# Contiguous picks, a later gate and weights made elsewhere in a convolution, state-space and attention kernel

**Profiler page.** How to read it: one execution, slowest core, us unless ns; L and a number is a source line. 1 busy time by engine, 2 the same in 40 slices (tenths; PEclk the granted TensorE clock), 3 DMA queues, 4 the chain that set the end, 5 groups by cost and what they waited for, 6 DMA issues and landing times.

```text
span 345.4 us, 5943 instructions
## 1 busy us (share of the span) xinstructions
PE 277.1 (80%) x2370; PEld 160.6 (46%) x2370; DVE 244.0 (71%) x190; ACT 219.1 (63%) x326; POOL 172.6 (50%) x103
## 2 busy tenths in 40 slices
PE   8887999998884445696787697579787998788983
PEld 3345777774530001344643393237556753236630
DVE  1179999961489999999499949997799513115731
ACT  1065777764579999999599968997656201435441
POOL 1515000000628999999599977997699400000000
PEclk9998999999996555868576855976589599999999
DMA  6200000000030000000000000000000000000001
GB/s 195 78 2 0 2 0 2 2 4 0 2 83 9 0 0 1 2 2 1 0 2 2 2 0 0 2 3 1 2 2 2 0 2 0 12 18 0 0 0 30
DMA packets 2506, 4.00 MB, mean 12 GB/s; under 512 B 687, under 2 KB 1712, under 8 KB 2480
## 3 DMA queue, kind: packets, MB, share of 16 engines
q1 hardware_dynamic: 2216, 3.45, 3.4%
q10 hardware_dynamic: 264, 0.20, 0.2%
HBM read 2.59 MB, written 0.26 MB: 8 GB/s over the span
## 4 chain that ended last, share of the span: by engine, by line
PE 46%; issue 20%; DVE 14%; POOL 9%; ACT 4%; DMA 4%; SPq 0%; DVEq 0%; ACTq 0%; POOLq 0%
PE ps L983 9%; POOL pool L443 9%; PE ps L1120 8%; DVE pool L768 6%; PE ps L993 5%; PE ps L1087 3%; PE ps L917 2%; DVE pool L274 2%; DMA pool<-x_dram 2%; PE ps L1127 2%; PE ps L1228 2%; PE ps L1297 2%; PE ps L1031 2%; ACT pool L558 1%; PE ps L1065 1%
## 5 line engine op out<-in xcount | busy, mean ns | idle before, releaser
L768 DVE TENSOR_TENSOR_SCAN pool<-ps,pool 128x1024 f32<-128x1024 f32 x63 | 143.4, 2286 | 2.9 <-POOL pool L443 1.3
L443 POOL TENSOR_TENSOR pool<-pool 128x1024 f32<-128x1024 f32 x58 | 134.8, 2350 | 17.6 <-ACT pool L558 15.4
L1087 PE MATMUL ps<-pool,picks 96*128 96x512 bf16 x120 | 52.2, 530 | 41.5 <-DVE pool L768 41.5
L564 ACT ACTIVATE ps<-ps,a_cols 128x1020 f32<-128x1020 f32 x64 | 69.4, 1085 | 10.3 <-DVE pool L745 8.4
L558 ACT ACTIVATE pool<-ps 128x1024 f32<-128x1024 f32 x58 | 59.2, 1021 | 17.2 <-PE ps L1087 15.5
L505 ACT ACTIVATE pool<-ps 128x1024 f32<-128x1024 f32 x36 | 35.0, 1021 | 16.4 <-PE ps L983 16.4
L1109 PE MATMUL ps<-pool 128*32 128x112 f32 x1024 | 44.2, 316 | 1.2 <-ACT pool L544 1.2
L274 DVE TENSOR_TENSOR pool<-pool 128x2048 f32<-128x2048 f32 x18 | 42.6, 2404 | 1.6 <-ACT pool L486 1.2
L1109 PEld LDWEIGHTS ps<-pool 128*32 128x32 f32 x1024 | 31.8, 132 | 25.0 <-issue 23.6
L1087 PEld LDWEIGHTS ps<-pool,picks 96*128 96x128 bf16 x120 | 8.8, 115 | 66.8 <-DVE pool L768 66.0
L983 PE MATMUL ps<-cst,pool 128*128 128x128 f32 x288 | 36.7, 281 | 3.1 <-DVE pool L274 2.1
(11 more groups left out here) (165 smaller groups left out, 263.9 us busy)
## 6 DMA issues: line engine op xcount, KB each, us to landing
pool<-ssm_w_dram SPq DMA_DIRECT2D x1, 896.0 KB, 8.8
pool<-pool SPq DMA_DIRECT2D x12, 64.0 KB, 2.0
pool<-offset_w_dram SPq DMA_DIRECT2D x1, 576.0 KB, 6.6
cst<-const_dram SPq DMA_DIRECT2D x1, 426.0 KB, 7.2
pool<-x_dram SPq DMA_DIRECT2D x2, 128.0 KB
pool<-conv_w_dram SPq DMA_DIRECT2D x1, 144.0 KB, 7.1
pool<-w_up_dram SPq DMA_DIRECT2D x2, 64.5 KB
out_dram<-pool SPq DMA_DIRECT2D x1, 128.0 KB
```

Source lines behind the costliest of these rows:

```text
L443: pool_e.tensor_tensor(dbx[e % 3], bx, delta_wide[n % 2], ALU.mult).then_inc(pool_dbx_ready, 1)
L564: act.activation(decay[:, :, 1:HW], decay[:, :, 1:HW], ACT.Exp, scale=a_cols[:, PER * g + j:PER * g + j + 1]).then_inc(da_ready, 1)
L768: dve.tensor_tensor_scan(state[e % RING], slot(e), dbx[e % 3], 0.0, ALU.mult, ALU.add)\
L1087: ins = pe.matmul(slot(e)[:, column_half(c)], picks[:, j * 128:(j + 1) * 128], stack[0:96, g * SEQ + c * BANK:g * SEQ + (c + 1) * BANK], s ...
```

**Old kernel.**

| | us |
|---|---|
| median of 3 runs (lowest, highest) | 345.2 (344.88, 347.12) |
| profiled execution, its time | 347.23 |
| its span | 345.4 |
| TensorE busy | 277.1 (80%) |
| VectorE busy | 244.0 (71%) |
| ScalarE busy | 219.1 (63%) |
| GpSimd busy | 172.6 (50%) |

**Computes.**

```python
x = x + _L0_conv_ref(_gn(x), offset_w, offset_b, weight, bias)       # x is (8, 32, 16, 16)
t = _to_tokens(x)                                                    # (8, 256, 32)
t = t + _L1_attn_ref(_ln_t(t), W_in, W_delta, W_B, W_C, W_out, A, D)
t = t + _L1_ffn_ref(_ln_t(t), w1, b1, w2, b2, wq, wk, wv, wo, attn_mask, ffn_mask)
x = _from_tokens(t, x)

def _L1_attn_ref(x, W_in, W_delta, W_B, W_C, W_out, A, D):           # a selective scan
    xs, z = jnp.split(x @ W_in, 2, axis=-1)                          # 64 inner channels each
    delta, Bv, Cv = xs @ W_delta, xs @ W_B, xs @ W_C
    deltaA = jnp.exp(jnp.einsum('bld,dn->bldn', delta, A))           # d: 64 channels, n: 64 states
    deltaB = jnp.einsum('bld,bln->bldn', delta, Bv)
    def step(state, inp):
        dA_i, dB_i, x_i, C_i = inp
        state = dA_i * state + dB_i * x_i[:, None, :]
        return state, jnp.einsum('bdn,bn->bd', state, C_i)
    ...
    y = jnp.moveaxis(ys, 0, 1) * jax.nn.silu(z)
    return y @ W_out
```

**Patch.** Six edits. `crossed` is laid out by place first (word i*128 + the channel's column), so that a pick's weights are 128 words in a row; ScalarE's copy writes in that order. `pick` takes a range of places and is called for four at a time, behind the spreads of the steps 10 to 13 of a batch; the cross matmuls are spread over nine steps, and the chunks use the banks the other way round. The gate comes behind scans 28, 42 and 56 in place of 26, 40 and 54. GpSimd zeroes `c_placed` and `crossed` before it makes the mix weights, both behind the first layer norm, and `out_rows` gets a place of its own. VectorE makes the product of channels 7, 21, 35 and 49 too. In the tail the products of channels 56 to 59 are added up before the picks of the last batch, and the mix of the first three batches follows these, in bank 1 in place of bank 4.

```diff
         def on_pool(e):
-            return 2 <= e < DI - 4
+            return 2 <= e < DI - 4 and e % BATCH != 7
...
         def cross_upto(b, i):
             if b < BATCHES - 1:
-                return min(32 * CHUNKS, 32 * CHUNKS * (i + 1) // 11)
+                return min(32 * CHUNKS, 32 * CHUNKS * (i + 1) // 9)
...
+            pool_e.wait_ge(ln_out, 1)
+            pool_e.memset(c_placed, 0.0).then_inc(cross_zeroed, 1)
+            pool_e.memset(crossed, 0.0).then_inc(cross_zeroed, 1)
+
             pool_e.wait_ge(rows_ready, 1)
             pool_e.wait_ge(blocks_ready, 1)
             pool_e.tensor_tensor(w_mix[:, :].rearrange("p (b m c) -> p b m c", b=BATCHES, c=C),
...
-            pool_e.wait_ge(ln_out, 1)
-            pool_e.memset(c_placed, 0.0).then_inc(cross_zeroed, 1)
-            pool_e.memset(crossed, 0.0).then_inc(cross_zeroed, 1)
...
-                to = crossed[:, pair * SEQ:(pair + 1) * SEQ].rearrange("p (s q n) -> p s q n", s=2, q=PAIRS)
-                act.activation(to[:, side, :, 0:BATCH * STEP],
-                               bank(k % 2)[:, 0:PAIRS * BATCH * STEP].rearrange("p (q n) -> p q n", q=PAIRS),
+                to = crossed[:, pair * SEQ:(pair + 1) * SEQ].rearrange("p (i s q c) -> p s q c i", i=STEP, s=2, q=PAIRS)
+                act.activation(to[:, side, :, 0:BATCH, :],
+                               bank((k + 1) % 2)[:, 0:PAIRS * BATCH * STEP].rearrange("p (q c i) -> p q c i", q=PAIRS, i=STEP),
                                ACT.Copy).then_inc(cross_copied, 1)
...
-                if e >= BATCH + 12 and (e - 12) % BATCH == 0 and (e - 12) // BATCH <= BATCHES - 1:
-                    gate_batch((e - 12) // BATCH - 1)
+                if e >= 2 * BATCH and e % BATCH == 0:
+                    gate_batch(e // BATCH - 2)
...
-                    if k == 0 and b:
+                    if k == 1 and b:
                         pe.wait_ge(batch_gated, b)
...
-            def pick(b, pair):
-                pe.wait_ge(cross_copied, CHUNKS * b + 3 + pair)
-                mine = crossed[:, pair * SEQ:(pair + 1) * SEQ].rearrange("p (m i) -> p m i", i=STEP)
-                for i in range(STEP):
+            def pick(b, pair, places):
+                pe.wait_ge(cross_copied, CHUNKS * b + CHUNKS)
+                for i in places:
+                    at = (pair * STEP + i) * 128
                     ins = pe.matmul(bank(0)[:, pair * 128:(pair + 1) * 128].rearrange("p (x i) -> p x i", i=STEP)[:, :, i],
-                                    mine[:, :, i], ident.rearrange("p (x i) -> p x i", i=STEP)[:, :, i],
+                                    crossed[:, at:at + 128], ident.rearrange("p (x i) -> p x i", i=STEP)[:, :, i],
                                     start=True, stop=True)
...
-                    if b < BATCHES - 1 and 11 <= i <= 12:
-                        pick(b, i - 11)
+                    if b < BATCHES - 1 and i >= 10:
+                        pair, two = divmod(i - 10, 2)
+                        pick(b, pair, range(STEP // 2 * two, STEP // 2 * (two + 1)))
...
-            for pair in range(2):
-                pick(BATCHES - 1, pair)
             pe.wait_ge(chosen_ready, 2)
             pe.matmul(bank(3)[:, 0:HW], zero_bf[:, 0:128], zero_bf[:, 0:HW], start=True, stop=False)
             for e in range(LAST, DI - 2):
+                if e == DI - 4:
+                    for pair in range(2):
+                        pick(BATCHES - 1, pair, range(STEP))
+                    pe.matmul(bank(1), zero_bf[:, 0:128], zero_bf[:, :], start=True, stop=False)
+                    for b in range(BATCHES - 1):
+                        mix_batch(b)
                 pe.wait_ge(prod_ready, e - LAST + 1)
...
-            pe.wait_ge(scanned, DI - 1)
-            pe.matmul(bank(4), zero_bf[:, 0:128], zero_bf[:, :], start=True, stop=False)
-            for b in range(BATCHES - 1):
-                mix_batch(b)
```

15 lines of the change are left out of this document (8 added, 7 removed).

**Forecast.** It took VectorE's pace to bound the 64 scans and TensorE's the sampling and tail. Scans 6.8, start 2.8 and tail 2.5 us won sum to 12.1: 333.1 us against the median of 345.2, range 328.5 to 340.

**Outcome.** Change in run time: -3.0%.

The changed kernel takes 336.1 us (median of 4, 334.6 to 336.7), the kernel before in the same comparison 346.2 (344.9 to 347.7): a ratio of 0.970, 95% interval 0.964 to 0.976. That is 10 us faster, inside the range and 3 us above the forecast. The profiled execution took 334.6 us with a span of 332.8, against 347.2 and 345.4 before. It is the fastest of its four, and the one before was above its median, so the two traces differ by 12.6 us where the medians differ by 10.

The account below looks back on a forecast made before the run.

Parts of the forecast that it names:

- ScalarE's copy: ScalarE's copy into `crossed`, writing words 512 bytes apart: no change from 0.54 us; upper bound 1.25 us, 6 us lost.
- What bounds the kernel: The 64 scans run at VectorE's pace, 2.32 us apart; sampling and tail at TensorE's; gate waits total 13.9 us.
- Contiguous picks: TensorE's picks with contiguous weights: 0.13 us a pass at full clock, 0.17 at half, instead of 0.223.
- The rival that the picks stay as dear: Picks stay at 0.223 us a pass because their PSUM place, one word in eight, costs: 339.8 us, chance 0.12.
- Gate later: VectorE's gate in the scans, two scans later: its waits for the picks go, 13.3 us won.
- Denser cross matmuls: Cross matmuls in 9 steps, not 11: 13 half-clock steps cost 0.15 us each, 2.0 us lost; bounds 0 and 6.5.
- Extra products: One more scan input per batch made on VectorE: 4 x 1.1 us, 4.5 us lost; bounds 4.0 and 6.0.
- The prediction's own rule: Dearer ScalarE copy in the scans: 0.1 us absorbed, each microsecond more delays the next scan by one, over 12 copies.
- Weights moved: Start: mix weights made later on GpSimd; 1.75 us from gaps and 1.3 from TensorE's clock, 3.1 us won.
- The 0.3 us for the new place: GpSimd's memsets and weights at the new place, where VectorE has two contending instructions: 0.3 us lost, between 0 and 1.
- The tail: Add_late partly before picks and mix: 5.0 us won at full clock, less 2.5 for falling clock: 2.5 won; bounds 1.0, 5.0.
- The rival on the other side: ScalarE's copy so dear it holds the chain: change loses from 1.65 us on; 351.7 us at 2.2; chance 0.04.

Follow-up runs that it names:

- e6: Changed kernel with ScalarE's copy written place by place and without VectorE's extra products: 328.0 us, ratio 0.951 to the kernel before.
- e4: Changed kernel, same layout of `crossed`, but ScalarE's copy goes place by place, writing runs of 14 words: 333.8 us, ratio 0.960 to the kernel before.
- e1: Changed kernel with `crossed` laid out as before, so picks read every eighth word again: 339.2 us, ratio 0.980 to the kernel before.
- e9: Changed kernel with the layout of before (strided picks) and without VectorE's extra products: 335.5 us, ratio 0.969 to the kernel before.
- e8: Changed kernel with the copy place by place, no extra products, and cross matmuls over ten steps instead of nine: 327.9 us, ratio 0.946.
- e2: Changed kernel without VectorE's products for channels 7, 21, 35 and 49: 332.3 us, ratio 0.961 to the kernel before.
- e3: Changed kernel with GpSimd's mix weights made early again, ahead of the memsets: 340.6 us, ratio 0.985 to the kernel before.
- e7: Kernel before with the new layout alone, copy place by place and contiguous picks in eights: 337.4 us, ratio 0.977.
- e10: Changed kernel run again, unaltered: 336.0 us from two executions.
- e5: Changed kernel with the tail's order of before, last picks first, contiguous picks kept: 343.0 us, ratio 0.990 to the kernel before.

**Why the prediction was right, point by point.**

The total lies in the range, but in part by luck. The prediction named three signs that would show it wrong, and two of them came true: ScalarE's copy took 0.949 us (over 0.7), and the pick's pass 0.216 us in 11 of the 12 groups in the scans (over 0.2). The third, a clock of 0.5 all through the scans, did not: 10 of the 27 groups of cross matmuls ran at about 0.5, the others wholly or mostly at full clock. In the profiled execution the sum was hit because the scans' shortfall met a tail and a start that came out well, in part by chance. The scans can be added up from the runs:

| | forecast | measured | from |
|---|---|---|---|
| waits at the gates | 13.3 won | 13.3 won | before: 4.5 + 4.4 + 4.4 |
| denser cross matmuls, and all else in the schedule | 2.0 lost | 1.1 lost | e6 against before without these waits, 150.1 - 149.0 |
| extra products | 4.5 lost | 4.7 lost | e4 against e6 |
| ScalarE's copy | 0 | 3.6 lost | changed against e4 |
| sum | 6.8 won | 3.9 won | changed against before |

**What bounds the kernel.** Right: with the waits at the gate gone, the scans run near their own pace, and a relief anywhere else doesn't show unless it lies in the chain spread, copy, product, scan.

**Contiguous picks.** The step "I take 0.13 at full and 0.17 at half clock" was a little high at one end and low at the other: 0.117 and 0.216 us a pass. The 0.223 a pass of before was misread. The chain of the earlier trace rows lists the group from 161.95 on, while its first pass starts at 161.74; and the 18 records in 3.80 us of the earlier trace rows are 16 passes and two of the neighbours. The group takes 3.78 us, 0.236 a pass (0.234 in the steps of e1 and e9), so the contiguous load gives 0.02 a pass at half clock and 0.12 at full. The rival that the picks stay as dear was nearly true at half clock, false at full: the result still goes to one word in eight of PSUM, and at full clock that does not keep the pass above 0.117. Under the new schedule this hardly mattered to the scans, for 1.73 us of picks beside the spread make a step of 2.38 us, against a pace of 2.32.

**Gate later.** Right: the wait is gone in every kernel that has the new schedule, 13.3 us in all. e9 shows that it needs no cheap picks for that: even with strided ones only the wait in the tail is left. No run parts the later gate from the picks in fours, the nine steps and the exchanged banks, so which of them the waits needed is not shown.

**Denser cross matmuls, 2.0 us.** Right in kind, too large. Before the change the scans without the three waits took 149.0 us; e6, with the whole new schedule, takes 150.1. So 1.1 us is all there is to share out. In e6 the steps behind the first groups of the batches at half clock lose 0.8, at 0.16 to 0.30 each (forecast 0.15 to 0.24), but there are three of them and not 13: later groups at half clock cost nothing where TensorE had idle time to give, and most got the full clock. e8, with fewer cross matmuls a step, has the same scans once the late scan 3 is taken off.

**Extra products, 4.5 us.** Right in size: 4.7 us (e4 against e6). Beside the dear copy they cost 2.8 net (the changed kernel against e2), 3.7 without e2's late scan 3, for they give ScalarE some room.

**ScalarE's copy.** This is the step of the scans that failed: "I take no change, since nothing in the trace has ScalarE slow by the place it writes to." It grew from 0.535 to 0.949 us, between the bounds I gave, and e4 puts its price at 3.6 us in the scans. That no row shows a slow write was no reason for none: none of the rows had such a write, and the nearest row to one, the strided load, said 2.3 times. It is more than the 2.9 us that the scans fell short by; the smaller loss in the second line of the table gives 0.9 back. The prediction's own rule, 0.1 us absorbed and each microsecond beyond it lost 12 times, gives 3.7 us for the 0.41 measured. (By the same rule its 1.25 us would have cost 7.3, not the 6 it states.)

**Weights moved.** 1.9 us (e3) and 1.5 (e7) are shown as contention and a waiting TensorE. The other 1.3 that I added for the clock is what the first two traces differ by, but two of three traces with the early weights don't have it, so the 3.1 of the table was hit by luck. The 0.3 us for the new place was nil: GpSimd made both in 1.91 and 1.06 us there, and VectorE's split of delta took 1.71 us instead of 1.35, behind which TensorE was not late.

**The tail, 2.5 us.** Mis-sized: 5.8 in the first trace, 4.1 in e10. The step that failed is "Now the 12 passes of the mix, 256 columns each, would stand in that trough: up to 2.75 more". The clock fell less and later: 1.00 all through in one, where the mix takes 2.75 us as before, 0.88 in the other, where it takes 3.85, 1.1 more. And I had not seen that with the old order the picks would wait for ScalarE (e5), since before the change the copy of 0.54 us was over in time.

**The rival on the other side**, a copy so dear that it holds the chain, had the mechanism right: 3.7 us by its rule, 3.6 by e4. The copy stayed far from its 1.65 us, at 2.1 ns a word and not 3.7.

**What to carry to other kernels.**

A new layout has a writer and a reader: price both, and let the instruction walk so that its strided side is the one that pays nothing. Here the same layout cost 3.6 us or nothing, by the order of loops in one copy. When a wait of an engine ends at another's burst, it can be worth more to cut the burst in pieces and to ask for its result later than to make it cheap. Here the new schedule with the old picks (e9) took 10.1 us off the scans, the cheap picks in the old schedule (e7) 7.0. Before giving the bounding engine work to relieve another one, take away what loads the other: without the extra products and with the cheap copy the kernel takes 328.0 us and not 336.1 (e6).
